# exp(q) and the attention matrix kept as bf16 pairs, K's first chunk and K's maximum done another way, and some loads and stores moved

### What is the reference?

```
x = x + attn(layernorm(x))        # x: 16 sequences x 2048 tokens x 1024, f32
x = x + ffn(layernorm(x))

def attn(x):                      # 16 heads of 64
    xn = layernorm(x) * ln_g + ln_b
    q, k, v = xn @ Wq.T + bq, xn @ Wk.T + bk, xn @ Wv.T + bv
    q = softmax(q, over the 64 columns of a head)
    k = softmax(k, over the 2048 tokens)
    A = k.T @ v                   # 64 x 64 for each head and sequence
    return x + q @ A
def ffn(x):
    h = silu(x @ wg.T / 127) * (x @ wu.T / 127)   # 1024 -> 3072, int32 weights
    return h @ (wd.T / 127)                       # 3072 -> 1024
```

### What was edited?

- exp(q) is written as a bf16 pair (ACT copies the high part, VectorE subtracts it for the low part) to a scratch tensor laid out by chunk, s_q, in place of the f32 s_qT; the attention matrix becomes a bf16 pair as well, and a head pair's y is three bf16 products in place of one f32 product.
- K's first chunk is transposed by TensorE through two PSUM banks, with ACT copying the result out, in place of a DMA transpose; the preparation of the second chunk starts one weight tile earlier.
- K's maximum over the tokens is finished in two parts (columns, then row) that stand apart in the program; for the second sequence both stand inside V's first chunk. They use banks 6 and 7.
- The hidden values are stored through ACT's DMA queue in place of SyncE's, at another step of the seven products.
- In the last hidden block the loads of hidden values for the output stage and of the first down matrix are issued at the fourth pair in place of the block's start, the second down matrix earlier than before, and several buffers lie elsewhere.

```diff
     s_k = scratch("s_k", [TOK, D], F32)
-    s_qT = scratch("s_qT", [NDT, 128, TOK], F32)
+    s_q = scratch("s_q", [NCH, 128, NDT, 2, 128], BF16)
     s_h = scratch("s_h", [TOK, D], F32)
...
     mrow = A("mrow", [NDT, NSEQ, 128], F32, 4.5)
-    att = A("att", [128, NSEQ, NDT, 130], F32, 8)
+    att = A("att", [128, 2, NSEQ, NDT, 130], BF16, 8)
+    att32 = A("att32", [128, NDT, 64], F32, 28.5)
     x0 = A("x0", [128, 2, D], F32, 16.5)
...
     esum = A("esum", [128, D], F32, 48.5)
-    qc = A("qc", [128, 2, NDT, 128], F32, 24.5)
+    qc = A("qc", [128, NDT, 2, 128], BF16, 24.5)
     rb = A("rb", [128, D], F32, 32.5)
...
     kl = A("kl", [128, 3, D], F32, 192.5)
-    qs = A("qs", [128, 3, 512], F32, 192.5)
+    qs = A("qs", [128, 2, 512], F32, 192.5)
+    qp = [A(f"qp{i}", [128, 4, 2, 128], BF16, kb) for i, kb in enumerate((196.5, 5.5))]
     nx = [A(f"nx{i}", [128, 4, 2, 4, 128], BF16, kb) for i, kb in
-          enumerate((160.5, 168.5, 176.5, 184.5, 84.5, 92.5, 100.5, 66.5, 74.5, 128.5))]
-    ring = [A(f"ring{i}", [128, 7, 4, 128], BF16, kb) for i, kb in enumerate((108.5, 198.5, 52.5, 59.5))]
+          enumerate((160.5, 168.5, 176.5, 184.5, 98.5, 106.5, 198.5, 66.5, 74.5, 128.5))]
+    ring = [A(f"ring{i}", [128, 7, 4, 128], BF16, kb) for i, kb in enumerate((84.5, 91.5, 52.5, 59.5))]
     hf = A("hf", [128, 4, 512], F32, 136.5)
...
     wdn = [A(f"wdn{i}", [128, NPAIR, 512], BF16, kb)
-           for i, kb in enumerate((40.5, 168.5, 180.5, 84.5, 96.5, 52.5, 136.5))]
+           for i, kb in enumerate((40.5, 84.5, 168.5, 180.5, 96.5, 52.5, 136.5))]
     h1 = [A(f"h1{i}", [128, D], F32, kb) for i, kb in enumerate((80.5, 124.5))]
...
         tfree[j] = [d]
-        return a, d
+        return a, (b, d)
     def turned(j, ready, i, *after):
...
         return [tok]
+    def turned_first(j, ready, i):
+        hl = hlbuf[j]
+        out = []
+        for v in range(2):
+            for k in range(NDT):
+                tok = P.op("tensor", lambda e, v=v, k=k: e.transpose(
+                    pbb[v][:, k * 128:(k + 1) * 128], hl[:, v, k * 128:(k + 1) * 128], identb),
+                    *((ready[v], c_idb, pfree[6 + v]) if k == 0 else ()), signal=k == NDT - 1)
+            m = act(lambda e, v=v: e.copy(xt[:, i, v].rearrange("p a b -> p (a b)"), pbb[v]), tok)
+            pfree[6 + v] = [m]
+            out.append(m)
+        hlfree[j] = [tok]
+        return out
     stg = Slots(2)
...
     mbc = {}
+    mcols = {}
     kmtok = {}
...
     def prep_c(c):
         i = c % 8
-        xready[c] = turned(c % 2, nready[c], i, xts.free[i])
+        xready[c] = turned(c % 2, nready[c], i, xts.free[i]) if c else turned_first(0, nready[c], i)
         xstore[c] = P.dma("gpsimd", f"xst{i}", s_xT[c],
                           xt[:, i].rearrange("p v a b -> p (v a b)"), xready[c])
-    def max_done(s):
+    def max_columns(s):
         out = []
         for h in range(2):
-            i = next_bank()
+            i = 6 + h
             for j in range(4):
...
             out.append(m)
-        i = next_bank()
-        tr = P.op("tensor", lambda e, i=i: e.transpose(pb[i][0:NDT, 0:128], mcol[:, s, :], ident),
-                  out, pfree[i])
-        m = dve(lambda e, i=i: e.tensor_copy(out=mrow[:, s, :], in_=pb[i][0:NDT, 0:128]), tr)
-        pfree[i] = [m]
+        mready[s] = tok
+        mcols[s] = out
+    def max_row(s):
+        tr = P.op("tensor", lambda e: e.transpose(pb[6][0:NDT, 0:128], mcol[:, s, :], ident),
+                  mcols[s], pfree[6])
+        m = dve(lambda e: e.tensor_copy(out=mrow[:, s, :], in_=pb[6][0:NDT, 0:128]), tr)
+        pfree[6] = [m]
         d = P.dma("sync", f"mst{s}", s_m[s].rearrange("(k p) -> k p", p=128), mrow[:, s, :], m)
         mbc[s] = P.dma("sync", f"mld{s}", m_bc[:, s, :], s_m[s].partition_broadcast(128), d)
-        mready[s] = tok
     wkl = []
...
             weight_pair("k", 0, k, wkst[:, k, :], wkl[k])
-        if k == 4:
+        if k == 3:
             prep_a(1)
...
         if c == CPS + 1:
-            max_done(0)
+            max_columns(0)
+        if c == CPS + 2:
+            max_row(0)
         if c == CPS + 6:
             z = dve(lambda e: e.memset(att, 0.0))
-            z1 = dve(lambda e: e.memset(att[0:64, :, :, 128:129], 1.0), z)
-            c_att = dve(lambda e: e.memset(att[64:128, :, :, 129:130], 1.0), z1)
+            z1 = dve(lambda e: e.memset(att[0:64, 0, :, :, 128:129], 1.0), z)
+            c_att = dve(lambda e: e.memset(att[64:128, 0, :, :, 129:130], 1.0), z1)
         if c >= NCH - 4:
...
     load_k(1)
-    max_done(1)
     wfree[0] = [klast]
     ekfree = [[kstore[NCH - 2], kstore[NCH - 1]], [kstore[NCH - 2], kstore[NCH - 1]]]
-    vfree = [[mready[0], mready[1]], [mready[0], mready[1]]]
+    vfree = [[], []]
     esfree = []
...
                 m = dve(lambda e, n=n, q=q, ps=ps: e.tensor_tensor(
-                    out=att[ps, s, 4 * n:4 * n + 4, 64 * q:64 * q + 64],
+                    out=att32[ps, 4 * n:4 * n + 4, :],
                     in0=pb[b0 + n][ps, :].rearrange("p (a b) -> p a b", b=128)[:, :, 64 * q:64 * q + 64],
                     in1=rk[ps, s, 4 * n:4 * n + 4].unsqueeze(2).to_broadcast([64, 4, 64]),
-                    op=OP.mult), r, last, c_att)
+                    op=OP.mult), r, last, hlfree[0], attready.get(s - 1))
                 out.append(m)
             pfree[b0 + n] = [out[-2], out[-1]]
-        attready[s] = out
+        attready[s] = []
+        for q in range(2):
+            ps = slice(64 * q, 64 * q + 64)
+            hi = dve(lambda e, q=q, ps=ps: e.tensor_copy(
+                out=att[ps, 0, s, :, 64 * q:64 * q + 64], in_=att32[ps]), out, c_att)
+            attready[s].append(dve(lambda e, q=q, ps=ps: e.tensor_sub(
+                out=att[ps, 1, s, :, 64 * q:64 * q + 64], in0=att32[ps],
+                in1=att[ps, 0, s, :, 64 * q:64 * q + 64]), hi))
     exps(0)
...
             pi, tok = project("v", 1, xt[:, i], h, xready[c])
+            if c == 0 and h == 0:
+                max_columns(1)
+                vfree = [[mready[0], mready[1]], [mready[0], mready[1]]]
+            if c == 0 and h == 1:
+                max_row(1)
             m = dve(lambda e, pi=pi, hs=hs, c=c: e.tensor_add(
...
         xtok[c] = P.dma("sync", f"x{i}", x0[:, 0, :], x_in[c * 128:(c + 1) * 128, :], xs.free[0], extra)
-        qcl[c] = P.dma("sync", f"qc{i}", qc[:, i], s_qT[:, :, c * 128:(c + 1) * 128].transpose([1, 0, 2]),
-                       [qstore[(k, c // 4)] for k in range(NDT)], qcs.free[i], extra)
+        qcl[c] = P.dma("sync", f"qc{i}", qc.rearrange("p a v t -> p (a v t)"),
+                       s_q[c].rearrange("p a v t -> p (a v t)"), [qstore[(k, c // 4)] for k in range(NDT)], qcs.free[i], extra)
     def y_base(c):
...
     def y_part(c, n):
         nonlocal ytfree
...
         for j, p in enumerate(heads):
-            tok = mm(pb[b][:, j * 130:(j + 1) * 130], qc[:, i, p, :], att[:, s, p, :], j == 0, True,
-                     *((qcl[c], attready[s], pfree[b]) if j == 0 else ()), signal=j == m_ - 1)
+            for o, (v, w) in enumerate(((0, 0), (0, 1), (1, 0))):
+                tok = mm(pb[b][:, j * 130:(j + 1) * 130], qc[:, p, v, :], att[:, w, s, p, :],
+                         j == 0 and o == 0, o == 2,
+                         *((qcl[c], attready[s], pfree[b]) if j == 0 and o == 0 else ()),
+                         signal=j == m_ - 1 and o == 2)
         r = rq[:, n % 2, 0:2 * m_]
...
                              s_n[b, n].transpose([1, 0, 2]), [nstore[(b, n, j)] for j in range(4)], nxfree[i])
-    qfree = [[klast3] for _ in range(3)]
+    qsfree = [[klast3] for _ in range(2)]
+    qpfree = [[klast3] for _ in range(2)]
     nq = 0
     def load_q_block(b):
...
             pi, tok = group(pairs, wtok["q"][-1], [xready[4 * b + j] for j in range(4)], every=6, step=fill)
-            i = nq % 3
+            i = nq % 2
             nq += 1
             m = act(lambda e, pi=pi, i=i, k=k: e.activation(out=qs[:, i, :], in_=pb[pi], func=AF.Exp,
-                                                            bias=bq_col[:, k:k + 1]), tok, c_bq, qfree[i])
+                                                            bias=bq_col[:, k:k + 1]), tok, c_bq, qsfree[i])
             pfree[pi] = [m]
-            qstore[(k, b)] = P.dma("gpsimd", f"qst{i}", s_qT[k, :, b * 512:(b + 1) * 512], qs[:, i, :], m)
-            qfree[i] = [qstore[(k, b)]]
+            whole = qs[:, i, :].rearrange("p (c t) -> p c t", t=128)
+            hi = act(lambda e, i=i, whole=whole: e.copy(qp[i][:, :, 0, :], whole), m, qpfree[i])
+            lo = dve(lambda e, i=i, whole=whole: e.tensor_sub(out=qp[i][:, :, 1, :], in0=whole,
+                                                              in1=qp[i][:, :, 0, :]), hi, m, qpfree[i])
+            qsfree[i] = [lo, hi]
+            qstore[(k, b)] = P.dma("gpsimd", f"qst{i}", s_q[4 * b:4 * b + 4, :, k].transpose([1, 0, 2, 3]),
+                                   qp[i], lo)
```

(34 more changed lines are left out.)

### What did one profiled run look like?

How to read it: one execution, slowest core, us unless ns; L and a number is a source line. 1 busy time by engine, 2 the same in 40 slices (tenths; PEclk the granted TensorE clock), 3 DMA queues, 4 the chain that set the end, 5 groups by cost and what they waited for, 6 DMA issues and landing times.

```text
span 2958.2 us, 40093 instructions; the slowest of 8 cores (2941.8 to 2958.2 us)
## 1 busy us (share of the span) xinstructions
PE 2881.9 (97%) x13770; PEld 1377.1 (47%) x13770; DVE 1529.7 (52%) x2237; ACT 892.2 (30%) x1131; POOL 562.1 (19%) x458
## 2 busy tenths in 40 slices
PE   6999999999999999999999999999999999999999
PEld 2444445555545444444444444444344444444444
DVE  5665545333303332656465646564233457777776
ACT  2232211010023333434344434443222323333332
POOL 0110122122112112222232222222122211111111
PEclk9999999999999999999999999999999999999999
DMA  7887778777935658676877787777643464444443
GB/s 196 229 230 206 213 213 240 202 204 189 223 140 176 204 176 279 188 201 196 254 207 212 200 245 214 205 200 214 197 119 121 133 214 142 143 143 143 142 143 114
DMA packets 406951, 562.65 MB, mean 190 GB/s; under 512 B 150336, under 2 KB 300368, under 8 KB 405856
## 3 DMA queue, kind: packets, MB, share of 16 engines
q1 hardware_dynamic: 386912, 490.81, 55.1%
q0 software_dynamic: 19552, 69.28, 9.0%
q10 hardware_dynamic: 288, 0.01, 0.0%
HBM read 348.73 MB, written 196.62 MB: 184 GB/s over the span
## 4 chain that ended last, share of the span: by engine, by line
PE 80%; DMA 8%; DVE 5%; issue 3%; SPq 2%; ACT 2%; DVEq 0%; POOL 0%; ACTq 0%; POOLq 0%
PE pb L258 80%; DMA hb<-s_g 2%; DMA yT<-yhl 1%; DVE hr L1094 1%; SPq L85 1%; DMA s_g<-hf 1%; DMA stage<-Wv 1%; DVE hsum L1080 1%; DMA nx<-s_n 1%; DMA wb<-wd 1%; DVE acc L366 0%; DMA wkst<-Wk 0%; ACT t L330 0%; SPq L341 0%; DMA s_wd<-wb 0%
## 5 line engine op out<-in xcount | busy, mean ns | idle before, releaser
L258 PE MATMUL pb<-nx,ring 128*128 128x512 bf16 x5376 | 1176.2, 380 | 12.7 <-DMA nx<-s_n 5.6
L258 PEld LDWEIGHTS pb<-nx,ring 128*128 128x128 bf16 x5376 | 526.0, 98 | 636.5 <-issue 21.8
L258 PE MATMUL pb<-w,xt 128*128 128x512 bf16 x3072 | 678.0, 382 | 31.7 <-DMA xt<-hl 31.7
L258 PE MATMUL pb<-wdn,hr 128*128 128x512 bf16 x2688 | 583.8, 380 | 6.4 <-DMA wdn<-s_wd 4.9
L258 PEld LDWEIGHTS pb<-w,xt 128*128 128x128 bf16 x3072 | 302.7, 99 | 393.7 <-issue 44.9
L258 PEld LDWEIGHTS pb<-wdn,hr 128*128 128x128 bf16 x2688 | 263.3, 98 | 326.8 <-issue 12.8
L1017 POOL TENSOR_TENSOR ps<-ps 128x512 f32<-128x512 f32 x112 | 167.2, 1493 | 950.5 <-ACT ps L1016 950.5
L258 PE MATMUL pb<-xt,w 128*128 128x512 bf16 x1536 | 335.6, 379 | 0.1
L1020 POOL TENSOR_TENSOR ps<-ps 128x512 f32<-128x512 f32 x112 | 158.3, 1414 | 390.6 <-ACT ps L1019 374.0
L258 PEld LDWEIGHTS pb<-xt,w 128*128 128x128 bf16 x1536 | 150.2, 98 | 176.0 <-issue 0.3
L1088 ACT CAST hr<-hsum 128x1536 bf16<-128x1536 f32 x80 | 117.8, 1472 | 346.3 <-DVE hsum L1080 346.3
(11 more groups left out here) (98 smaller groups left out, 2137.8 us busy)
## 6 DMA issues: line engine op xcount, KB each, us to landing
ring<-s_wgu SPq DMA_DIRECT2D x96, 896.0 KB, 5.9
s_g<-hf SPq DMA_DIRECT2D x192, 256.0 KB, 7.2
hb<-s_g SPq DMA_DIRECT2D x64, 768.0 KB, 6.5
x<-x SPq DMA_DIRECT2D x64, 512.0 KB, 6.8
xt<-s_xT SPq DMA_DIRECT2D x64, 512.0 KB, 7.9
nx<-s_n SPq DMA_DIRECT2D x28, 1024.0 KB, 15.1
s_wgu<-wb SPq DMA_DIRECT2D x24, 896.0 KB, 5.5
s_xT<-xt POOLq DMA_DIRECT2D x32, 512.0 KB, 4.6
```

The source lines that it names most:

```text
L258: return P.op("tensor", lambda e: e.matmul(out, lhsT, rhs, start=start, stop=stop, skip_group_check=True), *after, signal=signal)
```

### How long did it take before?

| what | before |
| --- | --- |
| time, median of 3 runs | 2965.32 us (2959.83 to 2972.04) |
| the profiled execution's own time | 2959.74 us |
| its span on the slowest core | 2958.2 us |
| TensorE matmuls busy | 2881.9 us, 97% of the span |
| VectorE busy | 1529.7 us, 52% |
| ScalarE busy | 892.2 us, 30% |
| GpSimd busy | 562.1 us, 19% |
| chain of waits | TensorE 80%, DMA 8%, VectorE 5%, issue 3% |
| stores of the hidden values (s_g from hf), by SyncE's queue | 192 of 256 KB, 7.2 us to landing |
| loads of the hidden values for the output stage (hb from s_g) | 64 of 768 KB, 6.5 us to landing |

### What was expected?

TensorE, busy for 97% of the span, was taken to bound the kernel. Gains of 9, 7, 1, 8 and 6 us sum to 31, less 3 for added ACT and DVE work leaves 28: 2937 us, range 2916 to 2958.

### Did it help?

New time over old: 1.0066, so slower.

The changed kernel is slower: its time over that of the kernel before is 1.0066, with a 95% interval of 1.0044 to 1.0089, so about 20 us more than 2965.32 us (0.0066 x 2965): 2982 to 2990 us. The chance given to this side was 0.07, and the time lies outside the range. In some executions, of either kernel, one die's cores show a lower granted clock and a longer span; the times here are of executions without that, and the changed kernel's profile, which had one such die, is read on the other die's core 6, with a span of 2979.8 us. Its counterpart before is the core of the page, also core 6, with 2958.2 us.

A forecast was written before the change was run, and what follows sets the result against it.

The forecast's parts named there:

- this side: Whole kernel: slower than the kernel before by over 0.5%, chance 0.07.
- the last term of the sum: 192 stores issued by ACT and 128 more small ACT and DVE operations in the q stage: 3 us taken off.
- Three bf16 products for one f32 product of y: y products: 0.22 us a head falls to 0.165; 15 us over 256 heads, 9 counted to allow for weight loads.
- The strongest way to slower: y products: unhidden weight loads make 0.33 us a head, y loses 28 us; with ACT held by stores, about 2980 us.
- K's maximum in halves: K's maximum: waits of 5.2 and 2.3 us are taken away; 7 us counted.
- K's first chunk transposed by TensorE: First chunk's transpose: ends a 27.3 us wait, but an earlier start mostly lengthens the second wait; 1 us counted.
- The loads of the last hidden block and of the step to the output moved: Last hidden block and output step: moved loads, earlier second down matrix and another store queue return 8 and 6 us.

### Why was the prediction wrong?

The forecast was 2937 us, 28 us under the kernel before; the kernel came out 0.66%, about 20 us, over it. The main cause is the new queue of the hidden values' stores, ACT's in place of SyncE's: with these stores put back on SyncE alone the kernel took 0.9941 of the time before in place of 1.0066, 37 us less. The traces show two paths from that queue to TensorE. Issuing three of these stores held ACT for 9.97 us, and its copies, which free TensorE's PSUM banks, came late; and the DMA transpose of y (the product of exp(q) and the attention matrix), issued by SyncE 0.8 to 1.4 us after four such stores, took 7.0 to 9.9 us in place of 4.3 to 4.6, so VectorE freed y's banks late. On one core the first cost TensorE 8.7 us of waits in the hidden blocks with y and the second 11.8; what each is worth alone was not measured. The second cause is the place of the new subtraction for the low part of exp(q) in VectorE's order; with it moved 18 products later alone the ratio was 0.9991, 22 us less. With both put right it was 0.9861 (0.9819 to 0.9904, two runs), 41 us under the kernel before.

The step that failed was the last term of the sum: "I take off 3 us" for the 192 stores issued by ACT and the 128 small operations in Q's stage, because neither engine was near its limit. These measured 37 and 22 us. Busy shares were the wrong thing to look at. ACT was busy for 30% of the span before and 31% after, and in the hidden blocks with y 348.9 us with the stores on its queue and 350.4 us without them; yet what stands behind a long issue on an engine waits with it, and a transpose that lands late with these stores shows in no engine's busy time at all. VectorE was busy for 87 of 345 us in Q's stage before, and the added subtraction of 0.69 us cost by what it waited for and what it kept waiting: at one place it stood 5.45 us until ACT's exp and copy were done, y's own subtraction ready behind it for the last 3.5 of them.

The other terms, one by one:

- Three bf16 products for one f32 product of y: 9 us counted. A product of 130 columns takes 0.057 us, three heads 0.51 us in place of 0.67, so 256 heads should win 14 us, an estimate ((0.67 - 0.51) / 3 x 256 = 13.7). The strongest way to slower in the forecast, weight loads that aren't hidden behind these short products, did not happen. That its time of 2980 us lies near the measured one is luck: 37 of its 43 us over the forecast (9 + 28) were to come from y. Only the 6 left were for ACT held up by its stores, which was the main cause.
- The Trainium skill, "TensorE: Matmul & The Clock Gate", section "Back-to-back issue gap", gives N / 2.4 + 2.5 ns between single products at full clock, an estimate of 56.7 ns for 130 columns. The trace agrees: nine took 0.51 us, 0.057 us each. Its figure for sustained streams with weight loads, 81 ns at 128 columns, is not what these rows show.
- K's maximum in halves: 7 us counted, 5 measured (the step from K to V takes 6.8 us in place of 12.1).
- K's first chunk transposed by TensorE: 1 us counted, none measured. TensorE's first wait fell from 27.3 to 11.8 us, and K's last eviction is at 379.0 us in place of 378.6. That the time would go into later waits was right; which one was not: the wait on the next chunk that still goes by DMA was forecast to grow and fell on core 6 from 4.4 to 2.2 us, and waits of 3.4 us on the weights and 8.3 us at 248 us are new.
- The loads of the last hidden block and of the step to the output moved: 14 us counted. With the stores on SyncE the end of the hidden blocks takes 360.0 us in place of 369.0 and the step 35.8 in place of 39.1, 12 us. In the changed kernel only the step's part shows, since an issue of four stores that held ACT for 11.19 us, right behind the moved loads, fell into the hidden blocks' end and TensorE stood 5.27 us for it.

These terms make 31 us (13.7, 5.3 and 12.3) where 31 were counted. With both causes removed the gain is 41 us. Of the rest, 7 us are idle time of TensorE that the hidden blocks with y had before (6.9 of 825 us, against 0.1 of 812 with the stores on SyncE). 5.6 of them were waits on y's product, where the DMA transpose of y came 3.8 to 4.6 us after four stores in SyncE's queue and took 5.7 to 8.5 us; at their new place in the program the same stores come after the transpose, and it takes 4.3 to 4.6. This is read from the traces; no run moved the stores' place alone.

The idle time of TensorE in the hidden blocks with y rose by 17 us (6.9 to 24.2), and putting the stores back won 32 us there. It gave back more than the rise because the idle time of before goes too, and because the stops had cost clock: TensorE's busy time for the same products falls from 822.85 to 811.87 us. About 7 of these 11 us are clock, an estimate from the granted clock of stretches of five microseconds. After a stop of 3.80 us the granted clock of the next ten microseconds was 0.83 on the mean, after one of 5.27 us in the last hidden block it was 0.66.

### What carries over to other kernels?

Before a DMA is moved to the queue of an engine that computes, look at how long its issues take, the longest and not the median, and at what stands behind them on that engine: here the median was 0.53 us and the longest 9.5. Look too at which DMA on the other queues is issued just after it and who waits for that one: here it was a transpose that took 2.6 to 5.5 us longer. Before an operation is added to an engine that works in order, ask what it waits for and what ready work it will keep waiting; moving it behind that work cost nothing here and won 22 us. A queue is best moved to an engine on which nothing that TensorE waits for stands behind it.

### What was not expected of the hardware?

The issue of one and the same store took 0.37 to 9.55 us on ACT. The three longest groups of issues (9.65 to 11.19 us) came where the DMA share was 1.00 to 1.04, but a full share is not enough: two stores issued at 1412.17 us took 1.17 us together at a share of 1.00. What else makes an issue long is not shown. The Trainium skill, "DMA: Bandwidth & Descriptors", section "Issuing engines are not separate DMA queues", says that issuing on several engines saves only the sequencer's time to initiate a DMA, usually small beside the DMA itself. This trace shows that the time need not be small: 9.97 us for three stores whose median from issue to landing was 4.9 us.

The transpose of y took 4.3 to 4.6 us when it was issued on SyncE's queue ahead of four stores, and 7.0 to 9.9 us when it was issued 0.8 to 1.4 us after four stores on ACT's queue. Why it is that much later is not shown.

Short products of 130 columns with a weight load before each ran at 0.057 us, as dense as long ones: 0.216 us for 512 columns is 0.055 for 130.
